# Reordering three engines' programs in a fused attention and expert kernel

### What does this kernel compute?

```python
xn = _layernorm(x)
q, k = rope(elu(q) + 1), rope(elu(k) + 1)
attn = softmax(einsum('bhnd,bhmd->bhnm', q, k) * scale)
s = einsum('bhnm,bhmd->bhnd', attn, v) + lepe          # lepe: 3-tap convolution of v
h_s = _experts_mlp(xn, g_shared, ...).sum(axis=-2)     # 2 shared experts
gpk, i_topk = top_k(sigmoid(xn @ centroids), 2)
h_r = (gk[..., None] * take_along_axis(routed_all, i_topk)).sum(axis=-2)
g = silu(xn + h_s + h_r)
return x + s * g
```

### What does the change do?

In the routed blocks VectorE handles the maximum tile of a step before it splits the next block's weights and tokens into high and low parts (`split`, in step 1 of a block), and TensorE issues the maximum's product behind the step's second-layer products (`down`), where it stood ahead of them. In the attention items GpSimd runs `silu` and the two combines behind it ahead of `front`, and in item 0 it copies values ahead of the 16 gathers.

```diff
@@ experts, tensor
-                    if u >= SHARED:
-                        ahead.tensor(pe, u - SHARED, q)
                 if i >= LAG:
                     down(*order[i - LAG])
+                if i < len(order) and u >= SHARED:
+                    ahead.tensor(pe, u - SHARED, q)
@@ experts, vector
-                if next_at(u, q):
-                    split(u + 1 - SHARED)
                 if u >= SHARED:
...
                     ahead.vector(dve, u - SHARED, q)
+                if next_at(u, q):
+                    split(u + 1 - SHARED)
@@ attention, gpsimd
-                if own_front(n):
-                    front(pool, nc.gpsimd, n + 2, par, Chain(pool, pool_own, own.take(FRONT_STEPS), passed))
-                if n == 0:
-                    gather(0, 0, KT * TOPK)
                 if gated_in(n) is not None:
                     silu(gated_in(n))
                     combine(n - 1, 1 - par, 0, own.take(POOL_OUT))
                     combine(n - 1, 1 - par, 1, own.take(POOL_OUT))
+                if own_front(n):
+                    front(pool, nc.gpsimd, n + 2, par, Chain(pool, pool_own, own.take(FRONT_STEPS), passed))
                 if m:
                     values(pool, n + 1, 1 - par)
+                if n == 0:
+                    gather(0, 0, KT * TOPK)
                 gathers(n)
```

### Where does the old version spend its time?

How to read it: one execution, slowest core, us unless ns; L and a number is a source line. 1 busy time by engine, 2 the same in 40 slices (tenths; PEclk the granted TensorE clock), 3 DMA queues, 4 the chain that set the end, 5 groups by cost and what they waited for, 6 DMA issues and landing times.

```text
span 1263.8 us, 19027 instructions
## 1 busy us (share of the span) xinstructions
PE 1183.1 (94%) x6756; PEld 745.6 (59%) x6756; DVE 851.6 (67%) x1600; ACT 775.0 (61%) x1417; POOL 390.9 (31%) x477
## 2 busy tenths in 40 slices
PE   4999999788989889999998999999899999989997
PEld 3888889677865445555554555555455555545542
DVE  6733242355448768878886787888778788877870
ACT  4544466443456557676665677667566766766676
POOL 0076560300026261431507052240705134160000
PEclk9799999999999889999998999999999999998999
DMA  9011235544320101110101012010102201010100
GB/s 322 10 48 47 84 118 154 142 125 125 114 65 23 42 8 33 30 36 11 41 20 22 19 30 49 12 37 10 35 3 46 50 12 32 13 31 8 35 3 5
DMA packets 69999, 64.86 MB, mean 51 GB/s; under 512 B 23952, under 2 KB 57616, under 8 KB 69392
## 3 DMA queue, kind: packets, MB, share of 16 engines
q1 hardware_dynamic: 65808, 55.24, 16.4%
q0 software_dynamic: 4096, 8.40, 2.2%
HBM read 30.06 MB, written 18.35 MB: 38 GB/s over the span
## 4 chain that ended last, share of the span: by engine, by line
PE 56%; POOL 8%; DVE 3%; DMA 2%; issue 1%; ACT 0%; SPq 0%; POOLq 0%; DVEq 0%; ACTq 0%
PE ps L1374 19%; PE ps L1386 17%; PE ps L1016 15%; PE ps L1047 2%; DVE neg_half L1096 2%; DMA picked<-answers,slot_i 2%; PE ps L1037 2%; POOL rope L897 1%; PE ps L1042 1%; POOL acc L1307 1%; POOL lep L1309 1%; POOL lep L1312 1%; DVE acc L1445 1%; POOL picked L1287 1%; POOL feat L886 1%
## 5 line engine op out<-in xcount | busy, mean ns | idle before, releaser
L1096 DVE TENSOR_REDUCE neg_half<-ps 128x1 f32<-128x512 f32 x1024 | 650.3, 684 | 170.5 <-PE ps L1016 161.6
L1414 ACT ACTIVATE prob<-ps 128x512 f32<-128x512 f32 x1024 | 551.3, 598 | 256.7 <-PE ps L1374 247.3
L1016 PE MATMUL ps<-k_raw,q_mask 128*128 128x512 f32 x1024 | 413.4, 404 | 43.2 <-DVE neg_half L1096 37.8
L1374 PE MATMUL ps<-q_raw,k_mask 128*128 128x512 f32 x1024 | 440.7, 435 | 4.2 <-ACTq L1407 4.0
L1374 PEld LDWEIGHTS ps<-q_raw,k_mask 128*128 128x128 f32 x1024 | 194.1, 190 | 245.0 <-ACT prob L1414 177.0
L1386 PE MATMUL ps<-prob,v_st 128*32 128x512 f32 x2048 | 277.1, 614 | 1.0 <-ACT prob L1414 0.7
L1016 PEld LDWEIGHTS ps<-k_raw,q_mask 128*128 128x128 f32 x1024 | 196.6, 192 | 83.8 <-DVE neg_half L1096 49.0
L595 ACT ACTIVATE hidden<-ps,w 128x512 f32<-128x512 f32 x92 | 63.0, 687 | 98.2 <-PE ps L504 98.2
L1325 POOL TENSOR_TENSOR result<-attn,acc 128x128 f32<-128x128 f32 x32 | 14.6, 456 | 328.7 <-DVE attn L1138 315.8
L886 POOL TENSOR_SCALAR feat<-pre 128x512 f32<-128x512 f32 x16 | 24.2, 1515 | 255.1 <-ACT expd L1058 255.1
L521 PEld LDWEIGHTS ps<-w,hidden 128*128 128x128 f32 x736 | 95.6, 193 | 5.6
(11 more groups left out here) (148 smaller groups left out, 1059.9 us busy)
## 6 DMA issues: line engine op xcount, KB each, us to landing
k_mask<-k_raw SPq DMA_DIRECT2D x64, 128.0 KB, 2.4
w<-in_w SPq DMA_DIRECT2D x23, 322.0 KB, 3.9
q_mask<-q_raw SPq DMA_DIRECT2D x64, 96.0 KB
slots<-zero SPq DMA_DIRECT2D x4, 1472.0 KB, 11.1
w_raw<-in_w SPq DMA_DIRECT2D x23, 256.0 KB, 2.9
x_tok<-slots SPq DMA_DIRECT2D x23, 256.0 KB, 3.2
answers<-y_tok SPq DMA_DIRECT2D x23, 256.0 KB, 2.3
x_q<-in_x SPq DMA_DIRECT2D x4, 512.0 KB, 6.3
```

The lines of the kernel that those rows point to most:

```text
L1016: nc.tensor.matmul(max_bank(par, k, lone_bank)[:, :], q_mask[par][:, j, qt * P:(qt + 1) * P], k_raw[par][:, kh * CH:(kh + 1) * CH], start= ...
L1096: nc.vector.tensor_reduce(out=neg_half[par][:, qt, j, kh:kh + 1], in_=max_bank(par, k, lone_bank)[:, :], axis=AX.X, op=ALU.max, negate=True)\
L1374: nc.tensor.matmul(score_bank(n, par, s)[:, :], k_mask[par][:, j, kt * P:(kt + 1) * P], q_raw[par][:, qh * CH:(qh + 1) * CH], start=True, ...
L1414: nc.scalar.activation(prob[s // J % 2][:, j, :], score_bank(n, par, s)[:, :], ACT.Exp, scale=SCALE)\
```

### What were the times without the change?

| | before |
|---|---|
| time, median of 3 runs | 1267.39 us (1265.81 to 1268.0) |
| profiled execution | 1265.6 us, span 1263.8 us, granted clock 0.976 |
| PE busy (TensorE matmul) | 1183.1 us, 94% |
| DVE busy (VectorE) | 851.6 us, 67% |
| ACT busy (ScalarE) | 775.0 us, 61% |
| POOL busy (GpSimd) | 390.9 us, 31% |
| PE busy in 270 to 375 us (routed blocks with maxima) | 93.91 of 105.00 us |
| PE busy in 438 to 470 us (item 1) | 26.61 of 32.00 us |
| PE busy in 470 to 655 us (items between) | 184.48 of 185.00 us |
| PE busy in 655 to 700 us (item 5) | 39.66 of 45.00 us |
| chain that ended last | PE 56%, POOL 8%, DVE 3% |

### Did it help?

New time over old: 0.9658, so faster.

| | before | after |
|---|---|---|
| time, median | 1267.49 us (8 runs, 1263.01 to 1268.6) | 1223.29 us (8 runs, 1222.14 to 1224.99) |
| span of the profiled execution | 1263.8 us | 1220.3 us |
| PE busy | 1183.1 us (94%) | 1173.3 us (96%) |
| DVE / ACT / POOL busy | 851.6 / 775.0 / 390.9 us | 850.4 / 774.5 / 391.3 us |

The kernel became faster by 44.2 us: ratio 0.9658, 95% interval 0.9645 to 0.967. No engine has less to do. TensorE's 9.8 us less of busy time are in part matmuls that no longer run at half clock: the three groups that fill attention (L1374, L1016, L1386) took 8.5 us less in sum. Another 3.9 us are the routed blocks' first product (L502, on average 483 ns before and 441 after), which reads shorter once the maximum's product stands in front of it, with TensorE's edit alone too (438 ns).

The account below looks back on a forecast made before the run. TensorE was taken to bound the kernel, busy nearly all the time except where VectorE holds back a maximum tile. 1267.4 - 31 (attention) - 11 (routed blocks) + 0.6 (item 0) = about 1226 us, range 1217 to 1242.

Parts of the forecast that it names:

- 31 us less in attention: Attention items 1, 5, 9 and 13: VectorE's wait for GpSimd's combine goes; four stalls cost 31 us.
- 11 us less in the routed blocks: Routed blocks: most of TensorE's 1.0 us wait for the maximum goes; about 1.0 us a block, 11 us in all.
- 0.6 us more in item 0: Item 0: the copy of values delays the gathers by about half a microsecond, and VectorE waits for these; plus 0.6.
- priced a stall at 7.9 us: Attention: two intervals between weighings took 14.0 us, elsewhere about 3.1 each, so a stall costs about 7.9 us.
- silu would be in time: Attention: started at 442.9, silu and first combine end near 452.4, ahead of the 455.8 at which VectorE wants them.
- a later front would not hurt: Attention: front moves back about 11 us, but its output is wanted only in the next item, some 20 us later.
- The other way to slower: Routed blocks: x_lo late for first products, 1.5 us in 22 blocks; with late front near 1300 us; slower 0.03.
- a new wait at a later step: Routed blocks: perhaps 0.3 us comes back at the next step, since split now delays that step's output and maximum.
- exposed loads of weights: Routed blocks: exposed loads, given no size of their own, counted within the gain of about 1.0 us a block.

### Why was the prediction right, and where its sizes were off?

The forecast was 1226 us, 31 us less in attention, 11 us less in the routed blocks and 0.6 us more in item 0; measured were 1223.29 us, 44.2 us less than before. The profiled pair gives 30.5 us for attention and 14.6 for the routed blocks.

**The main cause** is that VectorE no longer waits for GpSimd in the four items that apply silu, so that TensorE no longer stops there. With only silu and its combines (the multiplications by the gate, which free VectorE's output buffer) put ahead of front (the preparation of features), the kernel took 1236.89 us, 30.0 less than before; with GpSimd's old order kept and VectorE given another buffer to write to, it took 1237.62 us, 29.3 less. VectorE's wait itself was 23.6 us in all.

**More than the wait.** The forecast priced a stall at 7.9 us by the distance between TensorE's weighings of the values (L1386), not at TensorE's idle time, which was 5.2 to 5.4 us, because TensorE came back from it slower. That held: from ScalarE's first tanh to its last, three batches on, the kernel before took 675.6 us (441.8 to 1117.4) and the one after 652.1 us (429.7 to 1081.8), 7.8 us less for each batch. The tanh after the change:

```profile
L1427 ACT ACTIVATE tanh_b<-acc x4: 1067/1069/1072, 429.7 to 1081.8; 128x1024 f32<-128x1024 f32 x4
```

The rows show why a stall cost more than its idle time: behind the one of item 1 the granted clock was 0.50 from 463 to 468.5 us, the 1.2 GHz level, while TensorE was busy nearly throughout (5.43 of 5.50 us); 5.5 us of work at half clock are 2.75 us at full clock, so about 2.75 us are lost on top of the idle time. The stalls of items 5 and 9 look the same: 0.50 for 5.7 and 5.6 us. The Trainium skill has this in "TensorE: Matmul & The Clock Gate", section "HAM oscillation — how this bites in real kernels": work that follows a wait can start cold, at half rate, and that comes on top of the wait. This trace agrees, with 5.2 us of idle time and about 2.75 us lost to the slow clock at the stall of item 1.

**That silu would be in time.** The forecast had silu and the first combine end about 3.4 us ahead of VectorE's write of its output; after the change they ended at 440.48 in item 1, 3.0 us ahead of the write at 443.48.

**That a later front would not hurt.** It did not, but the margin was put too wide: the forecast moved front back by about 11 us and had some 20 us left to the next item's use. Front ended at 453.04 in item 1, and TensorE's first use of features in item 2 (L1047) came at 466.68, 13.6 us later; before, the two were 34.3 us apart (452.35 and 486.64). Measured from the start of the tanh, front moved back by 12.8 us, since it now waits for the tanh as well as for silu and the combines, and the stall that went brought the next use 7.8 us nearer. The other way to slower that the forecast named, a late low part of the tokens (`x_lo`), did not come either: TensorE's one wait for it, 1.5 us at the start of the routed blocks, is the same before and after.

**The routed blocks were mis-sized.** The forecast gave 1.0 us for each of 11 blocks, 11 us in all: TensorE's wait of 1.0 for the bank that VectorE's maximum frees, less 0.3 for a new wait at a later step, plus something for exposed loads of weights. Measured were 1.19 us a block (9.02 to 7.83), 13.1 us for the 11, and 14.6 us over the whole routed stretch of the profiled pair; with only the maximum put ahead of split on VectorE the kernel was 13.2 us faster. The term that was mis-sized is the 0.3 us charged because split (the high and low parts of the next block's weights and tokens) would delay the next output and maximum: with both edits no wait of TensorE for a maximum is left in these blocks, and with VectorE's edit alone a wait of 0.27 us shows on the weight load without making the block longer (7.82 us). What brought the 1.5 us beyond the 11 blocks stays open; about 1.0 of it lies in a wait for a DMA at the very first maximum, 4.72 us before and 3.69 after. The forecast also counted the two edits as one, a maximum taken first and a product pushed back; within a block they are alternatives. With only TensorE's product pushed back, a block took 8.13 us and the kernel became 10.0 us faster.

**Item 0.** Copying values ahead of the gathers of the routed answers was forecast to cost 0.6 us, since VectorE waits for the gathers, not TensorE for the values. The order was not timed by itself, but the traces show its size: from front's start to the first gather it took 11.84 us with the gathers first, in the kernel before and in three of the four partial changes (11.85 in the fourth), and 12.18 after, so the copy delays the gathers by 0.34 us. In the time from the first score to VectorE's first addition of a gathered tile this drowns: 64.3 us after, and 63.4 to 65.5 us in the five kernels with the gathers first. The earlier copy moved nothing forward: in the kernel before it ended at 423.32, ahead of the weighing at 424.62 that reads it, and from the first addition to the weighing it took 1.9 us both times.

### What carries over to other kernels?

When one engine runs independent jobs in a fixed order, look for the job whose buffer another engine needs first, and put those with slack behind it; if the order cannot change, one more buffer for the waiting write does the same. Price a stall by the distance between the same instruction before and behind it, not by the idle time, since TensorE may come back at half clock, as it did here. Where a wait can be shortened from both ends, try each edit alone before counting both.

### What did the runs show of the hardware?

GpSimd's silu beside a busy VectorE hardly slowed down. Its last addition (the fourth instruction, L1312) ran before the change while VectorE stood in its wait and TensorE and ScalarE had little to do, and after it beside VectorE's maxima, with all engines at work. The view of one line (min/median/max ns, first and last start), of the kernel before:

```profile
L1312 POOL TENSOR_TENSOR lep<-lep,x_b x4: 2337/2338/2339, 458.4 to 1133.9; 128x1024 f32<-128x1024 f32 x4
```

and of the kernel after:

```profile
L1312 POOL TENSOR_TENSOR lep<-lep,x_b x4: 2370/2382/2386, 437.0 to 1089.1; 128x1024 f32<-128x1024 f32 x4
```

That is 1.9% more. It comes out the same in the other runs: 2340 ns in the two changes of the routed blocks alone, where VectorE still stood in its wait, 2388 with silu put first alone, and 2383 with another buffer to write to. The Trainium skill says in "GPSIMD Engine Reference", section "8. Key points", that GpSimd shares its SBUF interfaces with VectorE and that contention comes with VectorE's instructions in a two-port mode or with two SBUF inputs. The trace fits that: the maxima read a single operand, from PSUM, and the cost beside them is 44 ns of 2338. Which engine's work makes up these 44 ns is not shown.
